# Graph attention with gathered keys and values: GpSimd copies each gather's index column itself and waits for the weighting of V per pair of steps

## The chip, the cores and the metric

One core of one Trainium2 chip. The metric is the device time of one execution in microseconds (us). The kernel before took 1655.04 us, the median of three runs (1653.73 to 1656.75).

## What is computed

The reference is one layer of a graph network on 3125 nodes with 256 features and 50,000 directed edges sorted by destination. Cut to what matters here:

```
q, k, v = layernorm(x) @ Wq.T + bq, ... Wk, bk, ... Wv, bv      # 8 heads of 32
sim[e, h]  = q[dst[e], h] . k[src[e], h] / sqrt(32)
attn       = softmax of sim over the edges that share dst
agg[n]     = sum over edges e with dst[e] = n of attn[e] * v[src[e]]
x1 = x + agg @ Wo.T + bo + linear_attention(layernorm(x))
x2 = x1 + mixture_of_8_experts(layernorm(x1))
```

The change lies in the edge attention, in how the rows of k and v of the source nodes come to be on the core.

## The kernel before, in words

The kernel runs in stages: tables of edges and projections (to about 180 us), linear attention (to about 262 us), edge attention (to about 1300 us), output projection and routing, and the eight experts. Keys and values are written to one table in DRAM, `kv_d`, with a row of 520 numbers for each node: 256 of k, then 8 heads of 32 of v and a one.

**The edge attention** (`attention`) works on 416 steps of 128 edges, one edge to a partition, in 26 chunks of 16 steps (`U = 16`). In each chunk:

- GpSimd issues 16 gathers, one per step (L839): an indirect DMA reads for each of the 128 edges the row of `kv_d` of its source node, some 266 KB, into `slot[par][:, u, :]`. The column of 128 indices comes from `m.idx[:, par, u]`. There are two slot buffers, one for even and one for odd chunks. Two steps make a pair, and each of the 8 pairs has a semaphore, `arrived`.
- In the body of chunk n, TensorE spreads q to the edges (`spread_q`, L1036), VectorE multiplies by k (`at_prod`, L975, one instruction for each of the 8 pairs, after `arrived` of that pair) and reduces (`at_sc`, L896). Between these VectorE does the chain of the segmented maximum of chunk c = n - 1 (scans L914 to L950, `at_pT` L953), whose result ScalarE exponentiates and TensorE turns into `at_pp`.
- Then comes the weighting of V of chunk c: VectorE multiplies the v half of the slot by the weights (`at_pv`, L1010, once per pair, 8 in all, semaphore `pv_made`), TensorE sums by destination node (`at_pa`, L1093, semaphore `summed`, once per pair), and VectorE adds the sums of the pair two before into `agg` (L967). The `at_pv` of pair g waits until `summed` covers pair g - 2. When the 8 are through, the body of the next chunk begins.

**What sets the order around the change.** The slot of chunk c can be filled for chunk c + 2 once its `at_pv` has read it. ScalarE stages the indices: for each quarter q of the chunk (4 steps) `stage` (L844 to L848) waits for the second `at_pv` of that quarter and copies four columns of `m.src_e` into `m.idx`, semaphore `idx_ready`. GpSimd waits once per quarter (L836 to L838) for `idx_ready` and again for `pv_made`, then issues four gathers. Each engine has its own queue in program order, and nothing else is on GpSimd's in this stage. The first two chunks are gathered by `gather_chunk` (L526), so that the loop of L830 issues the gathers of 24 chunks, 384 in all. On ScalarE the same queue holds `hots` (L854, L858), which makes the matrix that `at_pa` uses, and four small steps of the chain. SyncE loads one 500 KB table per chunk (`at_locrow`).

Of the kernel before, what the change touches and what calls it, by code (L numbers as in the profile page):

```python
# [18 lines left out]
ACT = mybir.ActivationFunctionType  # L19
# [14 lines left out]
U = 16  # L34
# [30 lines left out]
def at(t, i):  # L65

    if isinstance(i, int):
        return t[:, i]
    a = t[:, bass.ds(i, 1)]
    return a.squeeze(1)  # L70


def wait(eng, sem, value):

    if isinstance(value, int) and value <= 0:
        return
    eng.wait_ge(sem, value)
# [445 lines left out]
def gather_chunk(pool, m, par, slot):  # L523

    for u in range(U):
        pool.indirect_dma_start(slot[:, u, :], None, m.kv_d,  # L526
                                bass.IndirectOffsetOnAxis(ap=m.src_e[:, par, u:u + 1].bitcast(U32), axis=0)).then_inc(m.sem.arrived[par * 8 + u // 2], 16)
# [218 lines left out]
def attention(nc, m):  # L746
# [5 lines left out]
    with ExitStack() as ctx:  # L752
# [35 lines left out]
        S = m.sem  # L788
# [4 lines left out]
        def rounds(eng, body):  # L793


            body(0, None, 1, 0, 0)
            body(1, 0, 2, 1, 0)
            with eng.Fori(1, CH // 2 - 1) as k:
                body(2 * k, 2 * k - 1, 2 * k + 1, 0, k)
                body(2 * k + 1, 2 * k, 2 * k + 2, 1, k)  # L800
            body(CH - 2, CH - 3, CH - 1, 0, CH // 2 - 1)
            body(CH - 1, CH - 2, None, 1, CH // 2 - 1)
            body(None, CH - 1, None, 0, CH // 2)
# [7 lines left out]
        with nc.Block() as block:  # L811
            @block.sync
            def _(sp):
                def body(n, c, nxt, par, turn):
                    if n is not None:
                        wait(sp, S.hotT_made, n)
                        sp.dma_start(locrow[:, :], loc_c[bass.ds(n, 1), :].to_broadcast([TT, U * 128])).then_inc(S.loc_in, 16)
                rounds(sp, body)

            @block.gpsimd  # L820
            def _(pool):
                pool.memset(one[:], 1.0).then_inc(S.at_const, 1)
                pool.memset(row[:], -RESET).then_inc(S.at_const, 1)
                pool.memset(rowb[:], -RESET).then_inc(S.at_const, 1)
                pool.memset(fall2[:], 1.0).then_inc(S.at_const, 1)

                pool.iota(sign[:, 0:1], pattern=[[0, 1]], base=1, channel_multiplier=-2, allow_small_or_imprecise_dtypes=True).then_inc(S.at_const, 1)
                pool.iota(sign[:, 1:2], pattern=[[0, 1]], base=0, channel_multiplier=1, allow_small_or_imprecise_dtypes=True).then_inc(S.at_const, 1)
                gather_chunk(pool, m, 1, slot[1])
                with pool.Fori(1, CH // 2) as k:  # L830
                    for par in range(2):
                        for u in range(U):
                            if u % 4 == 0:

                                pool.wait_ge(S.idx_ready, 8 * k + 4 * par + u // 4 - 7)
                                pool.nop(nofuse=True)  # L836
                                pool.wait_ge(S.pv_made, U * k + U // 2 * par + u // 2 + 2 - U)
                                pool.nop(nofuse=True)  # L838
                            pool.indirect_dma_start(slot[par][:, u, :], None, m.kv_d,  # L839
                                                    bass.IndirectOffsetOnAxis(ap=m.idx[:, par, u:u + 1].bitcast(U32), axis=0)).then_inc(S.arrived[par * 8 + u // 2], 16)  # L840

            @block.scalar
            def _(act):
                def stage(c, par, q):  # L844

                    r = slice(4 * q, 4 * q + 4)
                    act.wait_ge(S.pv_made, U // 2 * c + 2 * q + 2)
                    act.activation(m.idx[:, par, r], at(m.src_e, c + 2)[:, r], ACT.Copy).then_inc(S.idx_ready, 1)  # L848

                def hots(c, g):  # L850

                    wait(act, S.hot_made, 4 * c + g)
                    for u in range(4 * g, 4 * g + 4):
                        last = act.activation(habs[:, u % 4, :], m.iota_w[:, :], ACT.Abs, bias=at(m.nloc_e, c)[:, u:u + 1])  # L854
                    last.then_inc(S.hot_abs, 1)
                    act.wait_ge(S.hot_abs, 4 * c + g + 1)
                    wait(act, S.summed, U // 2 * c + 2 * g - 2)
                    act.activation(hot[:, 4 * (g % 2):4 * (g % 2) + 4, :], habs[:, :, :], ACT.Relu, bias=m.one_col[:, 0:1],  # L858
                                   scale=-1.0).then_inc(S.hot_made, 1)

                def body(n, c, nxt, par, turn):
                    if c is None:
                        return

                    act.activation(bst[:, :], at(m.edge_any, c), ACT.Copy)
                    act.activation(bwd[:, :], at(m.bwd, c), ACT.Copy).then_inc(S.chain_act, 1)
                    hots(c, 0)

                    act.wait_ge(S.chain_pe, CHAIN_PE * c + PE_ENDS)
                    act.activation(row[:, :, :, 1:U + 1], pc[0:1, 128:384].rearrange("p (a h i) -> p a h i", a=2, h=H), ACT.Copy).then_inc(S.chain_act, 1)  # L870
                    hots(c, 1)
                    act.wait_ge(S.chain_pe, CHAIN_PE * c + PE_ENDS_BACK)
                    act.activation(rowb[:, :, :, 0:U], pc[0:1, 128:384].rearrange("p (a h i) -> p a h i", a=2, h=H), ACT.Copy).then_inc(S.chain_act, 1)
                    act.wait_ge(S.chain, CHAIN * c + FALL_CAP)
                    act.activation(fall2[0:1, :], fall[:, :], ACT.Exp, scale=float(HD) ** -0.5).then_inc(S.chain_act, 1)
                    act.wait_ge(S.chain, CHAIN * c + SHIFT)
                    act.activation(pT[:, :], pT[:, :], ACT.Exp, scale=float(HD) ** -0.5).then_inc(S.chain_act, 1)
                    for q in range(4):
                        if n is not None:
                            stage(c, 1 - par, q)  # L880
                        if q < 2:
                            hots(c, q + 2)
                rounds(act, body)

            @block.vector
# [830 lines left out]
```

## Time and profile before

| | |
|---|---|
| median of 3 runs | 1655.04 us |
| the profiled execution | 1656.82 us |
| its span in the trace | 1655.1 us (1.7 us lie around it) |
| TensorE busy | 65% |
| VectorE busy | 62% |
| GpSimd busy | 33% |
| ScalarE busy | 25% |
| granted TensorE clock, mean | 0.777 of full speed |

How to read it: no engine is busy for more than two thirds of the span, so the time is set by waits between engines and not by the amount of work of one. The stage that the change touches runs from 311 to about 1278 us. The profile is that of one execution; a time in it is told from the start of the span.

### The profile page before, as it was taken

The page shows a single profiled execution, that of the slowest core. Times are in us where ns is not written, and L with a number is a line of the kernel's source. Part 1 is how long each engine was busy: PE and PEld are TensorE (multiplying, and loading weights), DVE is VectorE, ACT ScalarE, POOL GpSimd, SP SyncE. Part 2 cuts the span into 40 slices and gives each one's busy share as a digit, 9 for nine tenths or more (in the row PEclk, how much of TensorE's full clock was granted, in tenths as well). Part 3 has the DMA queues.
Part 4 walks back from the last instruction along what each step waited for, and adds up shares of the span by engine and source line. Part 5 has one row for each costly group of instructions (what it writes and reads, how often), then busy time and mean ns, then how long its engine had stood idle before and what let it go on. Part 6 is the DMA issues. An engine that isn't in the chain of part 4 may idle for free. (4 is left out here: it accounts for less than half of the span.)

```text
span 1655.1 us, 21029 instructions
## 1 busy us (share of the span) xinstructions
PE 1074.3 (65%) x4109; PEld 700.9 (42%) x4110; DVE 1030.8 (62%) x2585; ACT 420.2 (25%) x1228; POOL 540.4 (33%) x625
## 2 busy tenths in 40 slices
PE   0499483556656565555565655565666784899996
PEld 0255252333333333333343433333343474567574
DVE  5399855666666566666666666666667753234343
ACT  1222251222222222222222222222223241131211
POOL 1244425234433333333344444433340000232321
PEclk9999755777777666777777777776767875899998
DMA  4422404344444444444444444444440135142420
GB/s 141 64 64 64 127 17 128 103 116 118 127 126 117 115 115 115 115 115 117 121 122 127 126 127 125 128 126 124 115 112 18 40 121 182 34 152 97 159 81 11
DMA packets 80756, 175.93 MB, mean 106 GB/s; under 512 B 11448, under 2 KB 46556, under 8 KB 80721
## 3 DMA queue, kind: packets, MB, share of 16 engines
q0 software_dynamic: 37568, 119.84, 26.0%
q1 hardware_dynamic: 43153, 55.69, 10.5%
q8 instruction: 14, 0.23, 0.1%
q14 instruction: 21, 0.17, 0.0%
HBM read 158.45 MB, written 20.83 MB: 108 GB/s over the span
## 5 line engine op out<-in xcount | busy, mean ns | idle before, releaser
L1093 PE MATMUL at_pa<-at_pv,at_hot 128*125 128x264 f32 x832 | 326.7, 539 | 228.3 <-DVE agg L967 125.9
L1093 PEld LDWEIGHTS at_pa<-at_pv,at_hot 128*125 128x125 f32 x832 | 195.5, 256 | 330.6 <-issue 250.2
L1036 PE MATMUL at_pq<-q,at_hotT 125*128 x1248 | 235.4, 333 | 81.2 <-DVE at_prod L975 58.1
L839 POOL DMA_INDIRECT slot<-kv_d,idx x192 | 182.0, 948 | 301.8 <-ACT idx L848 247.9
L839 POOL DMA_INDIRECT at_slot<-kv_d,idx x192 | 182.0, 948 | 293.6 <-ACT idx L848 240.7
L1036 PEld LDWEIGHTS at_pq<-q,at_hotT 125*128 125x128 bf16 x1248 | 143.5, 115 | 168.3 <-issue 114.8
L967 DVE TENSOR_TENSOR agg<-agg,at_pa 125x264 f32 x416 | 176.7, 425 | 32.9 <-remote 6.2
L1010 DVE TENSOR_TENSOR at_pv<-at_slot,at_pp 128x528 f32<-128x528 f32 x104 | 71.9, 702 | 126.3 <-remote 64.2
L1010 DVE TENSOR_TENSOR at_pv<-slot,at_pp 128x528 f32<-128x528 f32 x104 | 71.8, 701 | 125.7 <-remote 94.1
L896 DVE TENSOR_REDUCE at_sc<-at_prod 128x16 f32<-128x512 f32 x208 | 139.3, 670 | 0.0
L854 ACT ACTIVATE at_habs<-iota_w,nloc_e 128x125 f32<-128x125 f32 x416 | 131.2, 387 | 0.2 <-issue 0.2
L848 ACT ACTIVATE idx<-src_e 128x4 int32 (+1 forms) x100 | 20.6, 206 | 390.0 <-DVE at_pv L1010 382.9
L1537 PE MATMUL xp<-slot,hm 128*128 128x256 f32 (+1 forms) x512 | 112.4, 380 | 0.9 <-ACT hm L1449 0.8
L1528 PE MATMUL xp<-hT,slot 128*128 128x489 f32 x256 | 109.4, 586 | 0.8 <-ACT hT L1441 0.8
L1537 PEld LDWEIGHTS xp<-slot,hm 128*128 128x128 f32 (+1 forms) x512 | 94.2, 185 | 17.5 <-ACT hm L1449 1.6
L1492 DVE TENSOR_TENSOR y<-xp,b 128x256 f32<-128x256 f32 (+1 forms) x32 | 13.6, 425 | 138.0 <-PE xp L1537 137.4
L858 ACT ACTIVATE at_hot<-at_habs,one_col 128x500 f32<-128x500 f32 x104 | 74.1, 713 | 75.9 <-PE at_pa L1093 62.4
L1471 POOL DMA_INDIRECT out<-yb,node_s x32 | 32.6, 1019 | 167.2 <-DVE yb L1504 167.2
L1449 ACT ACTIVATE hm<-xp,b 128x489 f32<-128x489 f32 x64 | 42.9, 670 | 163.9 <-PE xp L1528 163.0
L975 DVE TENSOR_TENSOR at_prod<-at_pq,at_slot 128x512 f32<-128x512 f32 x104 | 70.9, 682 | 15.7 <-DVE at_sc L896 8.5
L975 DVE TENSOR_TENSOR at_prod<-at_pq,slot 128x512 f32<-128x512 f32 x104 | 71.1, 683 | 15.2 <-PE at_pq L1036 6.7
L1528 PEld LDWEIGHTS xp<-hT,slot 128*128 128x128 f32 x256 | 49.8, 195 | 56.2 <-issue 52.2
(303 smaller groups left out, 1482.2 us busy)
## 6 DMA issues: line engine op xcount, KB each, us to landing
slot<-in_w SPq DMA_DIRECT2D x16, 1024.0 KB
at_locrow<-loc_d SPq DMA_DIRECT2D x26, 500.0 KB
kv_d<-vst SPq DMA_DIRECT2D x25, 128.9 KB
base<-in_x SPq DMA_DIRECT2D x5, 625.0 KB
kv_d<-kst SPq DMA_DIRECT2D x25, 125.0 KB
row_d<-base SPq DMA_DIRECT2D x5, 625.0 KB
out<-base SPq DMA_DIRECT2D x5, 625.0 KB
row_d<-q SPq DMA_DIRECT2D x5, 625.0 KB
```

The costliest lines, as they stand in the source:

```text
L839: pool.indirect_dma_start(slot[par][:, u, :], None, m.kv_d, bass.IndirectOffsetOnAxis(ap=m.idx[:, par, u:u + 1].bitcast(U32), axis=0)).the ...
L854: last = act.activation(habs[:, u % 4, :], m.iota_w[:, :], ACT.Abs, bias=at(m.nloc_e, c)[:, u:u + 1])
L858: act.activation(hot[:, 4 * (g % 2):4 * (g % 2) + 4, :], habs[:, :, :], ACT.Relu, bias=m.one_col[:, 0:1], scale=-1.0).then_inc(S.hot_made, 1)
L896: dve.tensor_reduce(sc[:, :, 2 * j:2 * j + 2].rearrange("p h i -> p i h"), prod[:, j % 2, :, :].rearrange("p i (h d) -> p i h d", h=H), X, ...
L967: dve.tensor_tensor(dst, dst, pa[u % 4][:, 0:H * VW].rearrange("p (h c) -> p h c", h=H), ALU.add).then_inc(S.added, 1)
L975: dve.tensor_tensor(prod[:, j % 2, :, :], pq[j % 2][:, :].rearrange("p (i d) -> p i d", i=2), slot[par][:, 2 * j:2 * j + 2, 0:D], ALU.mult ...
L1010: dve.tensor_tensor(pv[:, 2 * (g % 2):2 * (g % 2) + 2, :, :], slot[1 - par][:, two, D:KV].rearrange("p i (h c) -> p i h c", h=H), spread(p ...
L1036: mm = pe.matmul(pq[j % 2][:, (u % 2) * D:(u % 2 + 1) * D], hotT[:, u, :], at(m.q3, window)[:, part, :], start=(part == 0), stop=(part == 2))
L1093: mm = pe.matmul(pa[u % 4][:, 0:H * VW], hot[:, u % 8, :], pv[:, u % 4, :, :].rearrange("p h c -> p (h c)"), start=True, stop=True)
L1449: act.activation(hm[:, f, 0:CAP], p1[f % 2][:, 0:CAP], ACT.Relu, bias=at(b1, e)[:, f:f + 1]).then_inc(S.hm_made, 1)
L1528: mm = pe.matmul(p1[f % 2][:, 0:CAP], w1[par][:, c, f * 128:(f + 1) * 128], hT[par][:, c, 0:CAP], start=(c == 0), stop=(c == 1))
L1537: mm = pe.matmul(p2[i % 2][0:sizes[i], 0:D], hm[:, f, 128 * i:128 * i + sizes[i]], w2[par][:, f, :], start=(f == 0), stop=(f == FC - 1))
```

## The change

ScalarE's staging of indices is gone. GpSimd itself copies one column of 128 indices ahead of each gather, waits for that copy by a semaphore, and then issues the gather. It waits for `pv_made` once per pair of steps instead of once per four: before steps u and u + 1 it needs the `at_pv` of just that pair.

```
@@ GpSimd, the loop over pairs of chunks
                         for u in range(U):
-                            if u % 4 == 0:
-                                pool.wait_ge(S.idx_ready, 8 * k + 4 * par + u // 4 - 7)
+                            if u % 2 == 0:
+                                pool.wait_ge(S.pv_made, U * k + U // 2 * par + u // 2 + 1 - U)
                                 pool.nop(nofuse=True)
-                                pool.wait_ge(S.pv_made, U * k + U // 2 * par + u // 2 + 2 - U)
-                                pool.nop(nofuse=True)
+                            pool.tensor_copy(m.idx[:, par, u:u + 1], at(m.src_e, 2 * k + par)[:, u:u + 1]).then_inc(S.idx_ready, 1)
+                            pool.wait_ge(S.idx_ready, 2 * U * k + U * par + u + 1 - 2 * U)
+                            pool.nop(nofuse=True)
                             pool.indirect_dma_start(slot[par][:, u, :], None, m.kv_d, ...)
@@ ScalarE
-                def stage(c, par, q):
-                    r = slice(4 * q, 4 * q + 4)
-                    act.wait_ge(S.pv_made, U // 2 * c + 2 * q + 2)
-                    act.activation(m.idx[:, par, r], at(m.src_e, c + 2)[:, r], ACT.Copy).then_inc(S.idx_ready, 1)
...
-                    for q in range(4):
-                        if n is not None:
-                            stage(c, 1 - par, q)
-                        if q < 2:
-                            hots(c, q + 2)
+                    for g in range(2, 4):
+                        hots(c, g)
```

## Rows read from the trace of the kernel before

**Rows 1.** Waits between 311 and 1255 us: engine line, released by: total us, times, longest.

```profile
ACT idx L848 <- DVE at_pv L1010: 375.9, 56, 11.9
POOL slot L839 <- ACT idx L848: 247.9, 23, 30.6
DVE at_pv L1010 <- remote: 158.3, 34, 7.0
```

**Rows 2.** Timeline of one chunk, VectorE and TensorE: start, length, instruction, idle before.

```profile
707.51 1.31 DVE L1010 TENSOR_TENSOR at_pv<-slot,at_pp 128x528 f32<-128x528 f32 x2
...
715.08 0.70 DVE L1010 TENSOR_TENSOR at_pv<-slot,at_pp 128x528 f32<-128x528 f32 x1
...
716.74 1.16 PE L1093 MATMUL at_pa<-at_pv,at_hot 128*125 128x264 f32 x4
...
720.78 0.70 DVE L1010 TENSOR_TENSOR at_pv<-slot,at_pp 128x528 f32<-128x528 f32 x1 [4.10 <-remote]
...
727.22 0.70 DVE L1010 TENSOR_TENSOR at_pv<-slot,at_pp 128x528 f32<-128x528 f32 x1 [4.83 <-remote]
...
729.09 0.69 DVE L975 TENSOR_TENSOR at_prod<-at_pq,slot 128x512 f32<-128x512 f32 x1 [0.24 <-issue]
...
741.84 0.69 DVE L975 TENSOR_TENSOR at_prod<-at_pq,slot 128x512 f32<-128x512 f32 x1
...
746.63 1.31 DVE L1010 TENSOR_TENSOR at_pv<-at_slot,at_pp 128x528 f32<-128x528 f32 x2
```

**Rows 3.** The same timeline, ScalarE's index copies and GpSimd's gathers.

```profile
708.96 0.21 ACT L848 ACTIVATE idx<-src_e 128x4 int32 x1 [4.00 <-DVE at_pv L1010]
...
710.08 0.95 POOL L839 DMA_INDIRECT slot<-kv_d,idx  x1 [15.35 <-ACT idx L848]
...
711.33 0.95 POOL L839 DMA_INDIRECT slot<-kv_d,idx  x1 [0.30 <-issue]
...
723.86 0.95 POOL L839 DMA_INDIRECT slot<-kv_d,idx  x1 [0.30 <-issue]
...
729.15 0.95 POOL L839 DMA_INDIRECT slot<-kv_d,idx  x1 [4.34 <-ACT idx L848]
...
732.91 0.95 POOL L839 DMA_INDIRECT slot<-kv_d,idx  x1 [0.30 <-issue]
```

**Rows 4.** DMA traffic from 723 to 743 us, 40 slices of 0.5 us.

```profile
GB/s 183 200 258 175 258 183 208 216 8 0 0 0 0 0 0 108 100 316 117 158 266 92 225 266 208 233 42 0 0 0 0 0 0 0 0 0 0 0 0 0
```

**Rows 5.** The gathers' line: count, length min/median/max (ns), first and last start.

```profile
L839 POOL DMA_INDIRECT at_slot<-kv_d,idx x192: 943/949/958, 352.9 to 1241.7; - x192
```

**Rows 6.** Timeline of VectorE in the first chunk's weighting and in the 25th's.

```profile
311.40 1.31 DVE L1010 TENSOR_TENSOR at_pv<-slot,at_pp 128x528 f32<-128x528 f32 x2
...
1255.28 1.31 DVE L1010 TENSOR_TENSOR at_pv<-slot,at_pp 128x528 f32<-128x528 f32 x2
...
1266.47 0.70 DVE L1010 TENSOR_TENSOR at_pv<-slot,at_pp 128x528 f32<-128x528 f32 x1
```

**Rows 7.** GpSimd's groups by line: names, shapes, count, busy us, mean ns, idle before.

```profile
L424 POOL COPY xr<-xn 125x256 f32 (+1 forms) x25 | 10.0, 398 | 49.4 <-PE pt L505 49.4
L212 POOL TENSOR_SCALAR_AFFINE_SELECT ident<-ident 128x128 f32<-128x128 f32 x1 | 0.3, 294 | 0.2 <-POOL ident L210 0.2
L210 POOL MEMSET ident<- 128x128 f32 x1 | 0.2, 195 | 0.0
L215 POOL IOTA iota_p<- 128x1 f32 x1 | 0.1, 128 | 0.0
L1706 POOL MEMSET const-float32-1.0<- 128x1 f32 x1 | 0.1, 100 | 0.0
```

**Rows 8.** Timeline: an indirect DMA of GpSimd that had to wait for VectorE.

```profile
1442.56 0.43 DVE L1504 TENSOR_TENSOR yb<-y_lo,hb 128x256 f32<-128x256 f32 x1
...
1443.80 1.00 POOL L1471 DMA_INDIRECT out<-yb,node_s  x1 [2.52 <-DVE yb L1504]
```

**Rows 9.** Timeline of GpSimd: the gather right behind an iota, with no wait between.

```profile
263.45 0.97 POOL L526 DMA_INDIRECT at_slot<-kv_d,src_e  x1 [0.16 <-issue]
```

## The prediction

> **What bounds the kernel now.** I read the busy shares first: no engine is over two thirds, so waits set the time, and the change touches only the stage from 311 to 1278 us. Next the waits of that stage [rows 1]. Two look like the target of the change: ScalarE's index copy waits 375.9 us for at_pv, and GpSimd waits 247.9 us (and nearly as much again for the other slot) for that copy. Neither is what ends a chunk. The one that costs time is the third: VectorE, which paces the stage, waits 158.3 us ahead of at_pv for something that the view calls remote.
>
> The timeline of one chunk says what that is. The first at_pv starts at 707.51, the next chunk's at 746.63, a period of 39.1 us [rows 2]. From 311.40 to 1255.28 there are 24 such periods, 943.9 us, 39.33 on average [rows 6]; these 24 are the ones whose chunk issues gathers. The eighth at_pv starts at 727.22, 19.7 us into the chunk, after an idle 4.83. By the code it needs only the sums of pair 5, and their four matmuls began at 716.74 and take 1.16 us [rows 2]. So TensorE's work was done nine microseconds before its signal was acted on. GpSimd had issued 12 gathers without a pause, 1.25 us apart, the last at 723.86 [rows 3]. The traffic they cause falls to nothing in the slice from 727.0 to 727.5 [rows 4], which is when the eighth at_pv starts. In the 25th chunk, after the last gather of the stage (the line's last start is 1241.7 [rows 5]), the eighth at_pv starts 11.2 us after the first (1266.47 - 1255.28 [rows 6]). I read it so: **while a dense train of gathers runs, TensorE's signals reach VectorE late**, and a chunk with gathers loses 8.5 us to it. That the transfers are the cause is inferred, not shown.
>
> After the eighth at_pv come the first at_prod at 729.09 (1.9 us later), the last at 741.84, and the next at_pv at 746.63 [rows 2]. The body is 17.5 us long, 4.8 of it behind the last at_prod. The last gather starts at 732.91 [rows 3], its traffic ends at about 736.1 [rows 4], 3.2 us later, and 5.7 us before that at_prod. Arrivals are not late today. Without the held signals a chunk would need 11.2 + 1.9 + 17.5 = 30.6 us.
>
> **The change, part by part.**
>
> *ScalarE loses four copies of 0.21 us per chunk* [rows 3] and the waits ahead of them. It idles for most of a chunk, and the hot matrices behind the copies are made before they are needed. Worth nothing in itself: the idle time of ScalarE covers it. If that cover were gone it would be 0.8 us per chunk.
>
> *The first gather starts earlier.* Now it starts 2.57 us after the first at_pv (710.08 against 707.51 [rows 2, 3]): it waits for two at_pv and the index copy. In the new kernel the first at_pv releases it (0.70), then GpSimd starts its copy. The step from an own instruction to one waiting on it is 0.2 in [rows 7] (affine select behind the memset); I take 0.16. Then the copy and the step from copy to gather, both priced next.
>
> *Each gather gets a copy and a wait ahead of it.* This is the large term. Four pieces per gather:
> - the gather itself, 0.95 us [rows 3, 5];
> - from the end of a gather to the start of the copy: no row shows a compute instruction behind a gather. Bounds 0 and the 0.30 between two gathers [rows 3]. A gather behind a compute instruction starts 0.16 after it [rows 9], so about half of the 0.30 belongs to the gather that follows; I take 0.10.
> - the copy of 128x1: no row has it. A memset of that size is 0.10 and an iota 0.13. The affine select of 128x128, which reads as well as writes, is 0.294 against 0.195 for the memset, so 0.10 for the read; 0.20 in sum [rows 7]. Bounds 0.13 and 0.40, the latter the copy of 125x256.
> - from the end of the copy to the start of the gather. A gather that follows another without waiting hides its start-up; one that must wait shows it. The yb is ready at 1442.56 + 0.43, the indirect DMA that waits for it starts at 1443.80: 0.81 [rows 8]. After the index copy it is 0.91 (708.96 + 0.21 to 710.08 [rows 3]), with two waits in a row. I take 0.79, nearest to the single wait; bounds 0.78 and 0.91.
>
> Sum: 0.95 + 0.10 + 0.20 + 0.79 = **2.04 us from gather to gather, against 1.25 now**. The bounds give 1.86 and 2.56. The wait per pair for at_pv sits in the queue while the gather before it is still being generated, and at_pv runs well ahead of the gathers, so it costs nothing; if that cover went, each of the 8 waits would show some 0.1 us.
>
> In one sentence apart: the Trainium skill ("DMA: Bandwidth & Descriptors", section on the anatomy of a SWDGE DMA) gives about 50 ns for the sequencer's dispatch, which by itself would make the cadence 1.30 and this change nearly free; the 0.81 of [rows 8] speaks against it, and I go by the row.
>
> *The new period.* First gather at 0.70 + 0.16 + 0.20 + 0.79 = 1.85. The sixteenth 15 x 2.04 = 30.6 later, at 32.45; its data are in after 3.2 (35.65). The last at_prod waits for them, and the next chunk's first at_pv comes 4.8 later: **40.45 us**, against 39.33. So arrival, hidden today with 5.7 us to spare, becomes what is late next. For this the dense train must have gone, and with it most of the hold: at one gather of about 266 KB per 2.04 us the traffic is 130 GB/s where it is some 210 in the train of [rows 4], and falls idle between gathers. The forecast bears a good deal of remaining hold: the eighth at_pv may come as late as 20.9 (35.65 less 12.75 from first to last at_prod, less 1.9) and cost nothing.
>
> *Total.* 24 x 40.45 = 970.8 against 943.9, so +26.9. On the profiled execution (1656.82, of which 1.7 lie outside the span) that is 1683.7; the median of the runs stands 1.8 lower, so **1682**. Everything outside these 24 periods is unchanged.
>
> **The rivals.**
> - *GpSimd's cadence is under the break-even.* The period equals today's at (39.33 - 1.85 - 8.0) / 15 = 1.965 us. With the low bounds (gap 0, copy 0.13, step 0.78) the cadence is 1.86, the first gather at 1.77; by my guess an idle DMA lands in 2.7 instead of 3.2, and the period is 1.77 + 27.9 + 2.7 + 4.8 = 37.2: 1604. For it: only 0.075 us separates my sum from the break-even. Against: it needs two of three guesses at their low ends.
> - *The hold stays whole.* Signals held until GpSimd's traffic pauses. Then seven pairs, 14 gathers, go out before the eighth at_pv: 1.85 + 13 x 2.04 + 3.2 = 31.6, next at_pv at 31.6 + 1.9 + 17.5 = 51.0, 11.7 x 24 = 281 more: 1936. It decides once the eighth at_pv is later than 20.9. For it: I don't know the cause. Against: the sixth at_pv (715.08) follows without idle time though gathers have run since 710.08; only the seventh (4.10 idle) and the eighth are late [rows 2, 3], so it takes a dense train.
> - *The step from copy to gather is hidden* (the rule of the page): the cadence is today's 1.25 plus the copy, 1.45. If signals pass freely, the period is 1.85 + 21.75 + 8.0 = 31.6, which gives 1655 - 7.7 x 24 = 1470. If the train is still dense enough to hold them, the eighth at_pv is at 1.85 + 13 x 1.45 + 3.2 = 23.9, 4.2 later than now: 1756.
> - *The change does nothing* because GpSimd waits for at_pv anyway: it would need a cadence unchanged by the copy. No row allows that.
>
> **How the numbers follow.** About 0.2% either way (3.3 us) is what a measurement of this kernel can tell from no change. Forecast (arrival bound, cadence 1.97 to 2.2): 0.64, of which 0.07 fall within the 3.3 us. Cadence under 1.96: 0.22. Whole hold: 0.08. Hidden step: 0.03 with signals free, 0.03 with them held. Faster 0.22 + 0.03 = 0.25, same 0.07, slower 0.68. A tenth of a microsecond of cadence is 36 us of time. The range runs from a cadence of 1.86 to one of 2.24: 1615 to 1755. The forecast's own range is 1655 to 1745.
>
> **What the profile would show.** The gathers' starts 2.04 apart with a 128x1 COPY of about 0.20 ahead of each; at_prod, now released by a DMA or "remote" for its later pairs; the eighth at_pv 11 to 20 us into the chunk; hardly any idle time ahead of at_pv; the DMA traffic spread over 35 of 40 us. Wrong would be: cadence under 1.96 (then faster), at_pv still idle for over 5 us per chunk (then much slower), or a period that doesn't follow the sixteenth gather.

## The result, and the profile after

| | before | after |
|---|---|---|
| median | 1654.38 us (4 runs) | 1672.86 us (4 runs, 1671.07 to 1676.05) |
| profiled execution | 1656.82 us | 1672.57 us, span 1670.9 |
| VectorE, TensorE busy | 62%, 65% | 62%, 62% |
| GpSimd busy | 33% | 38% |

The change costs time: the ratio is 1.0117, 95% interval 1.009 to 1.0144, or 18.5 us between the medians. The forecast was 1682, and slower with a chance of 0.68.

The chain of waits from 311 to 1280 us shows what the chunk now waits for (engine and line, what released it: us in total, times, longest us):

```profile
POOL idx L837 <- DVE at_pv L1002: 221.6, 24, 31.0
...
DVE at_prod L967 <- DMA at_slot<-kv_d,idx: 124.2, 62, 4.1
DVE at_prod L967 <- DMA slot<-kv_d,idx: 119.2, 60, 4.1
...
DVE at_pv L1002 <- PE at_pa L1085: 44.6, 33, 1.7
```

The 158.3 us of at_pv for "remote" [rows 1] have no successor here. In their place stand 243 us of at_prod waiting for gathered rows, a wait that the list of before does not have. ScalarE's line with 375.9 us is gone with its copies, and that gave nothing, as it should: it was never the wait that ended a chunk.

VectorE's timeline of one chunk (start, length, instruction, idle before it), to be held against [rows 2]:

```profile
713.80 1.31 DVE L1002 TENSOR_TENSOR at_pv<-slot,at_pp 128x528 f32<-128x528 f32 x2
716.78 0.70 DVE L1002 TENSOR_TENSOR at_pv<-slot,at_pp 128x528 f32<-128x528 f32 x1 [1.67 <-PE at_pa L1085]
...
725.01 0.69 DVE L1002 TENSOR_TENSOR at_pv<-slot,at_pp 128x528 f32<-128x528 f32 x1
...
726.86 0.69 DVE L967 TENSOR_TENSOR at_prod<-at_pq,slot 128x512 f32<-128x512 f32 x1 [0.24 <-PE at_pq L1028]
...
744.82 0.69 DVE L967 TENSOR_TENSOR at_prod<-at_pq,slot 128x512 f32<-128x512 f32 x1 [2.02 <-DMA slot<-kv_d,idx]
...
748.75 0.69 DVE L967 TENSOR_TENSOR at_prod<-at_pq,slot 128x512 f32<-128x512 f32 x1 [2.51 <-DMA slot<-kv_d,idx]
...
753.53 1.31 DVE L1002 TENSOR_TENSOR at_pv<-at_slot,at_pp 128x528 f32<-128x528 f32 x2
```

The eighth at_pv comes 11.2 us into the chunk (725.01 - 713.80) where it came at 19.7. Those 8.5 us are given back in the body, where the later pairs wait for their rows, and a little more with them: the period is 39.7 us here. GpSimd's timeline of the same chunk is the reason:

```profile
714.73 0.18 POOL L837 COPY idx<-src_e 128x1 int32 x1 [8.23 <-DVE at_pv L1002]
715.69 0.97 POOL L840 DMA_INDIRECT slot<-kv_d,idx  x1 [0.78 <-POOL idx L837]
716.68 0.19 POOL L837 COPY idx<-src_e 128x1 int32 x1
717.65 0.97 POOL L840 DMA_INDIRECT slot<-kv_d,idx  x1 [0.78 <-DVE at_pv L1002]
...
745.20 0.97 POOL L840 DMA_INDIRECT slot<-kv_d,idx  x1 [0.78 <-POOL idx L837]
```

Each gather starts 1.955 us after the one before it, against 1.25 [rows 3], and the sixteenth starts 31.4 us into the chunk. The last at_prod follows it by 3.55, the next at_pv that by 4.78: 39.7 in sum, which is the period. The groups by line agree (busy us, mean ns; the gather of the other slot reads 974 ns):

```profile
L840 POOL DMA_INDIRECT slot<-kv_d,idx x192 | 187.3, 976 | 155.1 <-issue 74.4
...
L837 POOL COPY idx<-src_e 128x1 int32 x384 | 76.0, 198 | 224.6 <-DVE at_pv L1002 221.6
```

The traffic of 723 to 743 us, in slices of 0.5 us, is a comb with one tooth to a gather, where [rows 4] have solid trains and long gaps:

```profile
GB/s 108 158 266 0 100 216 216 0 133 216 183 0 133 266 133 0 116 275 142 0 133 283 117 0 133 266 133 8 133 291 100 50 125 308 50 58 83 366 25 92
```

For the whole stage, VectorE in the first chunk's weighting and in the 25th's:

```profile
314.13 1.31 DVE L1002 TENSOR_TENSOR at_pv<-slot,at_pp 128x528 f32<-128x528 f32 x2
...
1275.25 1.31 DVE L1002 TENSOR_TENSOR at_pv<-slot,at_pp 128x528 f32<-128x528 f32 x2
```

The 24 periods take 961.1 us, 40.05 on average, against 943.9 and 39.33 [rows 6]: 17.2 more. The stage begins 2.7 later, and what lies behind the 25th at_pv is 4.2 shorter; the sum, 15.7, is the difference of the two profiled executions (1672.57 - 1656.82). Where those two small terms come from I have not looked into.

Twenty periods are between 39.2 and 40.1, and four are 41.6 to 42.0. In each of those four one gather starts 2 us late:

```profile
767.25 0.97 POOL L840 DMA_INDIRECT at_slot<-kv_d,idx  x1 [2.84 <-issue]
```

2.84 of idle time where nearly all others have 0.78 (eleven have 0.89). The four are the 98th, 182nd, 266th and 350th of the loop's 384 gathers, 84 apart, and the same numbers come late in most of the kernels below.

### The profile page after: what moved, and what is told of

It reads as the page before. It is cut to its first block and busy times, and to the rows that moved or that the text cites. A ratio compares the mean times of both kernels' runs of the same rounds, so it can differ in the third digit from the quotient of the medians.

```text
span 1670.9 us, 22289 instructions
## 1 busy us (share of the span) xinstructions
PE 1039.4 (62%) x4109; PEld 672.8 (40%) x4110; DVE 1029.9 (62%) x2585; ACT 397.9 (24%) x1128; POOL 626.9 (38%) x1009
## 3 DMA queue, kind: packets, MB, share of 16 engines
q1 hardware_dynamic: 43153, 55.69, 10.5%
## 5 line engine op out<-in xcount | busy, mean ns | idle before, releaser
L1085 PE MATMUL at_pa<-at_pv,at_hot 128*125 128x264 f32 x832 | 286.8, 485 | 46.6 <-DVE at_pv L1002 20.6
L1028 PEld LDWEIGHTS at_pq<-q,at_hotT 125*128 125x128 bf16 x1248 | 134.1, 107 | 307.0 <-issue 257.1
L840 POOL DMA_INDIRECT slot<-kv_d,idx x192 | 187.3, 976 | 155.1 <-issue 74.4
L840 POOL DMA_INDIRECT at_slot<-kv_d,idx x192 | 187.1, 974 | 153.5 <-issue 78.8
L1085 PEld LDWEIGHTS at_pa<-at_pv,at_hot 128*125 128x125 f32 x832 | 176.6, 231 | 137.3 <-issue 69.1
L959 DVE TENSOR_TENSOR agg<-agg,at_pa 125x264 f32 x416 | 176.5, 424 | 26.9 <-DVE agg L959 6.3
L837 POOL COPY idx<-src_e 128x1 int32 x384 | 76.0, 198 | 224.6 <-DVE at_pv L1002 221.6
L1047 PE MATMUL at_pp<-ident,at_pT 128*128 128x128 f32 x26 | 12.4, 475 | 184.1 <-ACT at_pT L872 184.1
L1002 DVE TENSOR_TENSOR at_pv<-at_slot,at_pp 128x528 f32<-128x528 f32 x104 | 71.6, 698 | 24.3 <-PE at_pa L1085 22.9
```

The source lines that it names most:

```text
L837: pool.tensor_copy(m.idx[:, par, u:u + 1], at(m.src_e, 2 * k + par)[:, u:u + 1]).then_inc(S.idx_ready, 1)
L840: pool.indirect_dma_start(slot[par][:, u, :], None, m.kv_d, bass.IndirectOffsetOnAxis(ap=m.idx[:, par, u:u + 1].bitcast(U32), axis=0)).the ...
L959: dve.tensor_tensor(dst, dst, pa[u % 4][:, 0:H * VW].rearrange("p (h c) -> p h c", h=H), ALU.add).then_inc(S.added, 1)
L1002: dve.tensor_tensor(pv[:, 2 * (g % 2):2 * (g % 2) + 2, :, :], slot[1 - par][:, two, D:KV].rearrange("p i (h c) -> p i h c", h=H), spread(p ...
L1028: mm = pe.matmul(pq[j % 2][:, (u % 2) * D:(u % 2 + 1) * D], hotT[:, u, :], at(m.q3, window)[:, part, :], start=(part == 0), stop=(part == 2))
L1085: mm = pe.matmul(pa[u % 4][:, 0:H * VW], hot[:, u % 8, :], pv[:, u % 4, :, :].rearrange("p h c -> p (h c)"), start=True, stop=True)
```

## The experiments

My theory after the result, **A**: the cadence at which GpSimd issues gathers sets the period in two ways. The sixteenth gather sets when the last rows arrive, and a dense cadence holds TensorE's signals back. The change trades the second for the first. Rivals are named in the expectations. Below, where nothing else is said, the change is kept and the three lines ahead of the gather are replaced. "Before" was measured again with each set of runs (1654.8, 1649.45 and 1652.39 us), and ratios are against that. An overview, with the times within a chunk counted from its first at_pv. Left out are chunks with the late gather, and the first and the last two of the 24, which are up to 4 us shorter in some kernels. Where the spacings are uneven, the mean of a chunk's fifteen is given:

| kernel | us from gather to gather | eighth at_pv | period | median us | ratio |
|---|---|---|---|---|---|
| one copy per chunk | 1.25, in a train of 14 | 21.8 to 22.0 | 41.0 to 41.5 | 1699.04 | 1.0273 |
| before | 1.25, in a train of 12 and one of 4 | 19.6 to 19.8 | 39.0 to 39.6 | about 1652 | 1 |
| before, half rows | the same | 19.5 to 19.6 | 38.8 to 39.2 | 1649.74 | 1.0002 |
| copy one gather ahead | 1.33 | 16.4 to 20.1 | 37.5 to 41.4 | 1652.45 | 0.9971 |
| one copy per four | 1.39 mean | 13.5 to 15.5 | 37.5 to 39.5 | 1632.11 | 0.9905 |
| ahead, with a filler | 1.43 mean | 13.5 to 14.9 | 37.2 to 39.7 | 1625.65 | 0.9853 |
| one copy per three | 1.49 mean | 11.4 to 12.2 | 36.6 to 36.8 | 1582.54 | 0.9593 |
| one copy per pair | 1.59 mean | 10.7 to 11.2 | 34.0 to 34.4 | 1537.05 | 0.9287 |
| the same, first pair early | 1.59 mean | 10.5 to 11.6 | 33.6 to 34.1 | 1528.21 | 0.9248 |
| the change | 1.955 | 10.5 to 11.6 | 39.4 to 40.0 | 1672.86 | 1.0117 |
| the change, two copies | 2.05 | 10.8 to 11.2 | 41.1 to 41.4 | 1711.04 | 1.0345 |
| before, paced | 1.955 | 10.6 to 11.5 | 40.4 to 40.9 | 1695.92 | 1.0285 |

**One copy per pair of gathers.**

```
-    pool.tensor_copy(m.idx[:, par, u:u + 1], ...[:, u:u + 1]).then_inc(S.idx_ready, 1)
-    pool.wait_ge(S.idx_ready, 2 * U * k + U * par + u + 1 - 2 * U)
+    if u % 2 == 0:
+        pool.tensor_copy(m.idx[:, par, u:u + 2], ...[:, u:u + 2]).then_inc(S.idx_ready, 1)
+        pool.wait_ge(S.idx_ready, 16 * k + 8 * par + u // 2 + 1 - 16)
```

> One copy of two index columns and one wait for each pair of gathers. Theory A (the chunk is paced by GpSimd's train, and TensorE's signals are held only in a dense train): a pair takes 2 x 0.97 + 0.30 + 0.20 + 0.79 = 3.23 us, the sixteenth gather starts at 1.9 + 7 x 3.23 + 1.27 = 25.8, the period is 25.8 + 3.55 + 4.75 = 34.1 us, 24 x 6 = 143 us less than the changed kernel: 1530 us. Theory B (signals are held while any train runs at more than one gather per 2 us): the eighth at_pv comes at 22.6 + 3.2 = 25.8, the period is 45.2 us: 1797 us.

Measured: 1537.05 us, ratio 0.9287 [0.9253, 0.9321]. Run once more unchanged later (below) it gave 1537.44. GpSimd's timeline of a chunk of that second run:

```profile
727.00 0.18 POOL L838 COPY idx<-src_e 128x2 int32 x1 [8.67 <-DVE at_pv L1003]
727.97 0.97 POOL L841 DMA_INDIRECT slot<-kv_d,idx  x1 [0.79 <-POOL idx L838]
729.25 0.94 POOL L841 DMA_INDIRECT slot<-kv_d,idx  x1 [0.30 <-issue]
730.18 0.20 POOL L838 COPY idx<-src_e 128x2 int32 x1
731.16 0.97 POOL L841 DMA_INDIRECT slot<-kv_d,idx  x1 [0.78 <-POOL idx L838]
...
751.80 0.95 POOL L841 DMA_INDIRECT slot<-kv_d,idx  x1 [0.30 <-issue]
```

And VectorE's:

```profile
726.07 1.31 DVE L1003 TENSOR_TENSOR at_pv<-slot,at_pp 128x528 f32<-128x528 f32 x2
...
736.88 0.70 DVE L1003 TENSOR_TENSOR at_pv<-slot,at_pp 128x528 f32<-128x528 f32 x1
...
755.46 0.69 DVE L968 TENSOR_TENSOR at_prod<-at_pq,slot 128x512 f32<-128x512 f32 x1 [1.91 <-DMA slot<-kv_d,idx]
...
760.24 1.31 DVE L1003 TENSOR_TENSOR at_pv<-at_slot,at_pp 128x528 f32<-128x528 f32 x2
```

The second gather of a pair follows at 1.28 and the next pair's first at 1.91, 3.19 for two. The eighth at_pv is not held (10.8 us in), the sixteenth gather starts at 25.7, the last at_prod 3.7 later, the next at_pv 4.8 after that: 34.2, from the same three terms as the change's 39.7. Half of the waits on a copy that was just issued are gone, and with them 5.7 us of the train (31.4 to 25.7). Both parts of theory A hold here, and this kernel is faster than before and than the change.

**The copy one gather ahead.** Two copies at the start of a chunk, then the copy for gather u + 1 ahead of gather u, with a wait for copy u alone.

```
-    pool.tensor_copy(m.idx[:, par, u:u + 1], ...).then_inc(S.idx_ready, 1)
+    for v in ((0, 1) if u == 0 else (u + 1,) if u + 1 < U else ()):
+        pool.tensor_copy(m.idx[:, par, v:v + 1], ...).then_inc(S.idx_ready, 1)
```

> The copy for step u + 1 is issued ahead of gather u, so that the wait is for a copy that is long done. Both theories: the step from copy to gather no longer shows, the cadence falls from 1.96 to 0.97 + 0.20 + 0.16 = 1.33 us. With no hold the period is the 30.6 us of VectorE's own work: 1446 us. With the hold of a dense train the eighth at_pv waits for the fourteenth gather (1.9 + 13 x 1.33 + 3.2 = 22.4), period 41.8 us: 1715 us. I expect the latter, since 1.33 is nearly the 1.25 of the kernel before.

Measured: 1652.45 us, ratio 0.9971 [0.9938, 1.0005]. The same number of copies as in the change, and yet (GpSimd, a chunk that begins at 782.35):

```profile
785.22 0.20 POOL L838 COPY idx<-src_e 128x1 int32 x1
785.58 0.97 POOL L841 DMA_INDIRECT slot<-kv_d,idx  x1 [0.16 <-POOL idx L838]
786.54 0.20 POOL L838 COPY idx<-src_e 128x1 int32 x1
786.90 0.97 POOL L841 DMA_INDIRECT slot<-kv_d,idx  x1 [0.15 <-POOL idx L838]
```

The gather starts 0.16 after the copy ahead of it, as it did behind the iota [rows 9], not 0.78. So the 0.78 is the price of waiting for a result that has only just been asked for, not of a copy in the queue: cadence 1.33. And at 1.33 the hold is back, on VectorE:

```profile
795.83 0.70 DVE L1003 TENSOR_TENSOR at_pv<-slot,at_pp 128x528 f32<-128x528 f32 x1 [4.07 <-remote]
801.72 0.70 DVE L1003 TENSOR_TENSOR at_pv<-slot,at_pp 128x528 f32<-128x528 f32 x1 [4.28 <-remote]
```

The eighth at_pv comes 19.4 us in here (16.4 to 20.1 over the chunks), less than the 22.4 that I had expected for a hold: the signal need not wait for the end of the train. In one chunk the late gather broke the train at its sixth gather, and the eighth at_pv came at 10.8; the idle time then stood in the body, where at_prod waited 6.2 us for "remote". What the kernel gains in cadence it loses in held signals.

**One copy of all 16 columns per chunk.** The cadence of before (1.25), with the change's waits per pair.

```
-    pool.tensor_copy(m.idx[:, par, u:u + 1], ...[:, u:u + 1]).then_inc(S.idx_ready, 1)
+    if u == 0:
+        pool.tensor_copy(m.idx[:, par, 0:16], ...[:, 0:16]).then_inc(S.idx_ready, 1)
```

> One copy of all 16 columns by GpSimd behind the first at_pv, then gathers at the old cadence of 1.25 us with the wait per pair of the changed kernel. This is the change without its slow train. Theory A: the hold is back, the eighth at_pv waits for the fourteenth gather (1.9 + 13 x 1.25 + 3.2 = 21.4), period 40.8 us, 1690 us. Rival C (the hold came from ScalarE's staging or the wait per four steps, not from the train): no hold, period near 30.6 us, 1446 us.

Measured: 1699.04 us, ratio 1.0273 [1.0218, 1.0327]; the eighth at_pv at 21.9, the period 41.2. From the waits:

```profile
DVE at_pv L1003 <- remote: 201.7, 38, 9.0
```

Within 0.6% of A's 1690, so neither ScalarE's staging nor the wait per four was what held before: the rival falls. The hold is longer than before because 14 gathers now go out before GpSimd has to wait for a held at_pv, where it was 12: the two more are 2.5 us and the earlier start gives 0.65 back, 1.9 in sum, and the eighth at_pv is 2.2 later (21.9 against 19.7).

**A second copy ahead of each gather**, to a scratch column, everything else as changed.

```
+    pool.tensor_copy(pace[:, u:u + 1], at(m.src_e, 2 * k + par)[:, u:u + 1]).then_inc(S.idx_ready, 1)
     pool.tensor_copy(m.idx[:, par, u:u + 1], ...).then_inc(S.idx_ready, 1)
```

> The changed kernel with a second 128x1 copy (into a scratch column) ahead of each gather, no further wait. If the train sets the period, each gather is 0.19 us later than the one before it than now, 16 x 0.19 = 3.0 us per chunk and 24 x 3.0 = 73 us: 1746 us. If VectorE or another engine set it, no change: 1673 us.

Measured: 1711.04 us, ratio 1.0345 [1.03, 1.039], 38 more than the change. The expected 1746 rested on a second copy adding its full 0.19; the timeline shows that the two overlap:

```profile
740.83 0.20 POOL L838 COPY at_pace<-src_e 128x1 int32 x1
740.96 0.18 POOL L839 COPY idx<-src_e 128x1 int32 x1
741.91 0.97 POOL L842 DMA_INDIRECT slot<-kv_d,idx  x1 [0.78 <-POOL idx L839]
```

The second starts 0.13 after the first and ends 0.11 after it, so the cadence grows by 0.10 only. 15 x 0.10 x 24 = 36 us, and the first gather is 0.12 later (3 us over the stage): with the measured size, the train's price is what A says.

**Before, with a paced train.** Staging by ScalarE and waits per four stay; GpSimd copies a column to scratch and waits for it ahead of each gather.

```
+    pool.tensor_copy(pace[:, u:u + 1], at(m.src_e, 2 * k + par)[:, u:u + 1]).then_inc(S.paced, 1)
+    pool.wait_ge(S.paced, 2 * U * k + U * par + u + 1 - 2 * U)
     pool.indirect_dma_start(slot[par][:, u, :], None, m.kv_d,
```

> The kernel before, with ScalarE's staging and the waits per four steps as they were, and only a copy into a scratch column with a wait for it ahead of each gather, so that the gathers go out at the pace of the changed kernel. Theory A: no hold (the eighth at_pv about 11 us into the chunk), the first gather at about 2.9, period 2.9 + 15 x 1.955 + 3.55 + 4.75 = 40.5 us, 24 x 1.2 = 28 us more than the kernel before: 1683 us, 10 us above the changed kernel. Rival C (the change of staging freed the signals): at_pv still held, to 31 us into the chunk, and well over 1800 us.

Measured: 1695.92 us, ratio 1.0285 [1.0259, 1.0312]; 0.8% above the 1683 expected, since the period is 40.65 and, with the late gather, 42.8. VectorE and the first gather of a chunk:

```profile
722.51 1.31 DVE L1014 TENSOR_TENSOR at_pv<-slot,at_pp 128x528 f32<-128x528 f32 x2
...
733.78 0.70 DVE L1014 TENSOR_TENSOR at_pv<-slot,at_pp 128x528 f32<-128x528 f32 x1
```

```profile
725.49 0.97 POOL L843 DMA_INDIRECT slot<-kv_d,idx  x1 [0.78 <-POOL at_pace L840]
```

No hold (eighth at_pv at 11.3); the first gather 3.0 us in. So pacing alone removes the hold, and this takes the change apart: the paced train costs 46 us by the medians (1695.92 against 1649.45) and 40 by the 24 periods of the two traces (983.7 against 943.9), and the release by the first at_pv without ScalarE in between gives 23 back (961.1 us for the 24 periods; the first gather at 1.9 instead of 3.0, 1.1 x 24 = 26).

**Before, with gathers of half a row.** The loop's gathers bring 256 numbers instead of 520, and from other addresses: the v half is left out, and the rows are not those of the source nodes. Number and form of the gathers are the same.

```
-    pool.indirect_dma_start(slot[par][:, u, :], None, m.kv_d,
+    pool.indirect_dma_start(slot[par][:, u, 0:D], None, m.kv_half,
```

> The kernel before, with the 24 chunks' gathers reading rows of 256 numbers instead of 520 (through a view of the same table, so that the contents are not those of the nodes, and the v half of the slots keeps the first two chunks' rows): the same number of gathers at the same cadence, half the traffic. If the amount of traffic holds TensorE's signals, the hold is gone and the period falls to about 30.6 us: 1450 us. If issuing gathers on GpSimd at 1.25 us holds them, whatever they carry, the eighth at_pv stays at 19.7 and the time at 1655 us.

Measured: 1649.74 us, ratio 1.0002 [0.9991, 1.0012]. From the waits, and from the same chunk:

```profile
DVE at_pv L1010 <- remote: 145.6, 33, 6.2
```

```profile
721.50 0.70 DVE L1010 TENSOR_TENSOR at_pv<-slot,at_pp 128x528 f32<-128x528 f32 x1 [4.58 <-remote]
727.17 0.71 DVE L1010 TENSOR_TENSOR at_pv<-slot,at_pp 128x528 f32<-128x528 f32 x1 [4.05 <-remote]
```

The windows of the stage (PE clock, DMA share and GB/s at the end of the line) for this kernel:

```profile
311.00:1250.00 939.00, 556.50 (x2211) 356.46 (x2211) 630.09 (x1446) 240.79 (x721) 362.85 (x384) 0.73 0.22 66
```

and for one copy per pair (its second run):

```profile
312.00:1138.00 826.00, 519.40 (x2208) 326.55 (x2208) 627.27 (x1440) 219.53 (x624) 406.23 (x576) 0.72 0.48 138
```

66 GB/s and the hold is whole; 138 GB/s and there is none. In the chunk shown the train's traffic is at 0 GB/s from 726.5 us on, and the eighth at_pv starts at 727.17 all the same. It is not the bytes. What counts is how densely the gathers follow each other. Two readings of that remain, and no run here tells them apart: GpSimd's own issuing, or the 128 row transfers and the completion signals of each gather, which are as many at half the length.

**One copy per four gathers**, and **the copy one ahead with a filler copy**. Both were meant to issue a gather per 1.44 us on average, the one as bursts of four at 1.25, the other evenly; over a chunk's fifteen spacings it is 1.39 and 1.43.

```
+    if u % 4 == 0:
+        pool.tensor_copy(m.idx[:, par, u:u + 4], ...[:, u:u + 4]).then_inc(S.idx_ready, 1)
```

> One copy of four columns and one wait for it per four gathers, the wait for at_pv per pair as in the changed kernel. Four gathers take 4 x 0.97 + 3 x 0.30 + 0.20 + 0.79 = 5.77 us, a mean cadence of 1.44 in bursts of four. With no hold the sixteenth gather is at 1.9 + 17.3 + 3.8 = 23.0 and the period 31.3 us: 1465 us. If 1.44 on average is dense enough to hold the signals, as 1.33 was, it is 38 us or more: 1620 us or more. I expect the hold to appear in part of the chunks.

```
     # the copy one gather ahead, and behind it:
+    pool.tensor_copy(pace[:, u:u + 1], at(m.src_e, 2 * k + par)[:, u:u + 1]).then_inc(S.idx_ready, 1)
```

> The copy issued one step ahead, as in the run of that name, plus one more 128x1 copy per gather that nothing waits for closely. Cadence 1.33 + 0.11 = 1.44 us, evenly spaced. With no hold the sixteenth gather is at 2.0 + 15 x 1.44 = 23.6 and the period 31.9 us: 1480 us. If held as at 1.33: 38 us, 1640 us. Beside the run with four gathers in a burst it tells whether the mean rate or the length of a burst decides.

Measured: 1632.11 us, 0.9905 [0.9882, 0.9927], and 1625.65 us, 0.9853 [0.9833, 0.9874]. The eighth at_pv is at 13.5 to 15.5 and at 13.5 to 14.9: the bursts do hardly more harm than an even train of nearly the same mean. The late gather, a pause of 1.3 us here, now helps: where it falls on a chunk's tenth gather, the period is 34.1 and 35.7 us instead of 37.2 to 39.7.

**One copy per three gathers**, mean 1.49.

> One copy and one wait ahead of three gathers (the sixteenth alone): where between 1.44 and 1.61 us a gather does the hold set in? The spacings are two of 1.25 and one of 1.95, mean 1.48. Theory A (the train's mean rate counts, and the hold grows as the mean falls under 1.6): the 8th at_pv comes some 12 to 14 us into a chunk, a little under the 13.5 to 15 of the two kernels at 1.44; the 16th gather is issued at about 1.9 + 22.3 = 24.2, and the period is 36 to 38 with a hold in the weighting, or about 33 with none: 1570 to 1620, or 1510. Rival B (what counts is how many gathers stand 1.25 us apart without a copy among them, pairs being harmless): three in a row already hold, and the 8th at_pv comes at 15 or later, 1630 or more. If there is no hold at all, the threshold lies under 1.48, which the two kernels at 1.44 would bound from below, and the kernel is the fastest of all.

Measured: 1582.54 us, 0.9593 [0.957, 0.9616]: the time that A gave, and not the 1630 or more of rival B, but the hold sits elsewhere. In most chunks the weighting is nearly free (eighth at_pv at about 11.5), the sixteenth gather starts at 24.2, so arrival would allow 24.2 + 8.3 = 32.5, and the period is 36.7. The waits name the place:

```profile
DVE at_prod L968 <- remote: 63.0, 31, 3.6
```

TensorE and VectorE in the body of the chunk that begins at 679.3:

```profile
700.38 1.46 PE L1029 MATMUL at_pq<-q,at_hotT 125*128 x6 [2.78 <-DVE at_prod L968]
...
703.99 0.69 DVE L968 TENSOR_TENSOR at_prod<-at_pq,slot 128x512 f32<-128x512 f32 x1 [2.17 <-remote]
```

The matmuls end at 701.84, the at_prod that reads them starts 2.15 later. It is the same delay in another place: at_prod too waits for a signal of TensorE. With both places counted the loss falls as the spacing grows. At means of 1.39 and 1.43 the sixteenth gather starts at 22.9 and 23.3, so arrival would allow 31.2 and 31.6, and the period is 37.2 to 39.7: 6 to 8 us are lost. At 1.49 it is 4; at 1.59 none is seen.

**The first pair's copy early.** As one copy per pair, but each chunk's first pair is copied behind the last gather of the chunk before it; and beside it one copy per pair again.

```
     if u % 2 == 0:
-        pool.tensor_copy(m.idx[:, par, u:u + 2], ...).then_inc(S.idx_ready, 1)
+        if u:
+            pool.tensor_copy(m.idx[:, par, u:u + 2], ...).then_inc(S.idx_ready, 1)
 ...
+ # behind the last gather of a chunk
+ pool.tensor_copy(m.idx[:, 1 - par, 0:2], at(m.src_e, 2 * k + par + 1)[:, 0:2]).then_inc(S.idx_ready, 1)
```

> The kernel with a copy per pair of gathers, but the copy of each chunk's first pair is issued behind the last gather of the chunk before it, so that the first gather waits for the first at_pv alone. Theory A (the train sets the period from the first gather to the 16th, then 3.5 us of landing and 4.8 us from the last at_prod to the next at_pv): the first gather starts 1.5 instead of 1.9 us into a chunk, all others as much earlier, and 24 periods are each 0.4 us shorter: 10 us less than the kernel with the copy per pair, about 1527. Rival B (at 34 us TensorE and VectorE pace the chunk already, the train no longer does): no difference, 1537.

> The kernel with a copy per pair of gathers once more, unchanged, on the same chip as the one that copies each chunk's first pair early, so that the two stand side by side: 1537 again, within 0.3%.

Measured: 1528.21 us (1524.18 to 1529.31), 0.9248 [0.9227, 0.9269], against 1537.44 (1535.67 to 1537.75), 0.9307 [0.9288, 0.9326]. 9.2 us less where A said 10. VectorE and GpSimd at the start of a chunk:

```profile
722.95 1.31 DVE L1006 TENSOR_TENSOR at_pv<-slot,at_pp 128x528 f32<-128x528 f32 x2
...
724.50 0.97 POOL L843 DMA_INDIRECT slot<-kv_d,idx  x1 [9.02 <-DVE at_pv L1006]
```

The first gather starts 1.55 us in, not 1.90. Even at a period of 33.9 the train paces the chunk, and this is the fastest kernel of the study.

## Why the prediction was right

- **What bounded the kernel before** was read rightly: at_pv held for TensorE's signals while a dense train runs. Before with a paced train shows it from one side (no hold), one copy per chunk from the other (hold back, and more of it). The trace also records when a semaphore rises, and there `summed` rises at 720.76 and 727.20 us in the chunk of [rows 2], 0.02 us before the seventh and the eighth at_pv start and 4 and 9 us after the matmuls of pairs 4 and 5. So the signal is late, and not VectorE's answer to it. The other way it is prompt: TensorE's sums of the last two pairs begin 1.04 us after their at_pv ends, in the median, before and in the change alike. The ends of matmuls are modelled in the profile, so whether TensorE finishes late or only its signal travels late stays open.
- **The reason given for it was wrong.** The text had the 12 gathers' transfers as the cause, by inference, and used it in the step "at one gather of about 266 KB per 2.04 us the traffic is 130 GB/s where it is some 210". The hold did go, but not for that: halving the bytes leaves it as it was. That step came out right only because bytes and cadence go together in the change.
- **The cadence** was the large term: 2.04 forecast, 1.955 measured. By pieces: gap to the copy 0.10, measured 0.01; gather 0.95, measured 0.97; copy 0.20, measured 0.19; step from copy to gather 0.79, measured 0.78. The gap between two gathers was divided by guess, and none of it belongs behind the gather. It alone is 0.09 x 15 x 24 = 32 us. It was inside the stated bounds.
- **The rest of the period**: first gather 1.85, measured 1.89. Landing 3.2, measured 3.55: that figure was the end of the traffic, and at_prod starts a little after it. From the last at_prod to the next at_pv 4.8, measured 4.75 to 4.78. With the mended cadence and landing the period is 1.89 + 29.3 + 3.55 + 4.8 = 39.5; 39.7 was seen, since a few spacings are 2.04 to 2.12. The guess of the first rival that an idle DMA lands in 2.7 has nothing for it: the last at_prod follows the sixteenth gather by 3.37 us or more in every chunk of the change.
- **The late gather** was not foreseen. Once gathers are the bound it costs 2 us in four chunks, 0.33 us per period. The trace of before shows it twice (1.6 us of idle time instead of 0.30). The second time it cost 0.4 us. The first time GpSimd paused for only 1.3 us after the twelfth gather, where it is 4.3 in other chunks, VectorE waited another 6.2 us for "remote" in the body, and that period was 43.4 us instead of 39.1. So 4 to 5 of the 8 us were in the time before as well.
- **The total**: 24 x 40.05 and not 24 x 40.45, 17.2 us and not 26.9. The forecast's period term was 10 us high, because errors partly cancel: the cadence gave 0.085 x 360 = 31 too much, the landing 8, the late gather 8 and a few wider spacings 5 too little. The measured cadence lies 0.01 under the break-even of the first rival (1.965) and outside the forecast's own 1.97 to 2.2. By the prediction's own sign of being wrong ("cadence under 1.96 (then faster)") the kernel should have been faster. It is slower because that break-even used the landing of 3.2: with 3.55 it is 1.94. The direction was right, but a mis-sized landing and the late gathers carried it, and that is luck in part.
- **Two small slips in the working.** A cadence of 2.2 gives 1740 and not the 1745 of the forecast's own range, and the 1604 of the first rival lies under the low end of the stated range, which was reckoned with a landing of 3.2. Neither changes the forecast.
- **The rivals.** The whole hold did not appear at 1.955. The rival with a hidden step was worked out for a cadence of 1.45 with a hold to the end of the train: 1756. It counted the 0.30 between two gathers in full beside the copy. The copy one ahead, at 1.33, shows that a hold is there but ends before the train does: 1652, and 1626 at 1.43 with the filler.
- **The step from copy to gather.** It is 0.78 or 0.79 in 368 of the 384 gathers of the change and as much in every kernel that waits for a copy just issued, and 0.15 where the copy waited for was issued one gather earlier. The row of the yb [rows 8] priced it rightly. In a sentence apart: the Trainium skill ("DMA: Bandwidth & Descriptors", anatomy of a SWDGE DMA) has about 50 ns for the dispatch, and the cadence of 1.30 estimated from it is near the 1.33 of the copy one ahead, but not what a gather behind a fresh wait shows.

## What to carry to other kernels

On GpSimd an indirect DMA that waited for the copy just ahead of it started 0.78 us after that copy, and 0.15 us where the copy had been issued one gather earlier. Look for such pairs in your own trace, and issue the producer one consumer earlier, or one producer for several consumers. When a stage's time is set by a train, write the period as first issue + spacings + landing + tail (what follows the last arrival), and try the spacing on both sides: here the best lay between a kernel that was too dense and one that was too sparse, 7.5% below the one and 8.6% below the other. And when a prediction comes true, test the cause all the same: this one was right with a wrong mechanism under it, and only the tests showed that the spacing of the gathers is a thing to tune.

## What the runs showed of the hardware that I had not expected

- While GpSimd issues indirect DMAs every 1.25 to 1.49 us, TensorE's signals reach VectorE late: idle times of 4 to 6 us ahead of an at_pv, 9.0 at the most. The loss per chunk was 8.5 us at 1.25, 6 to 8 at 1.39 and 1.43, 4 at 1.49, and none seen at 1.59 or more. It does not depend on the bytes (66 or 121 GB/s in the stage, the same hold). By what path it comes about is not settled: no run here looked for it.
- ScalarE's wait for TensorE's carries in the chain is told as "remote" too with one copy per three (177.2 us), and with one copy per pair it is told as TensorE's again (69.0 us). That suggests that TensorE's signals to ScalarE are late as well; no run was made for it.
- Two copies of 128x1 in a row on GpSimd overlap: 0.20 and 0.18 each, but 0.31 from the first's start to the second's end.
- Every 84th indirect DMA of the loop can start late: by 2.07 us where it waits for a fresh copy (idle 2.85 instead of 0.78), by 1.3 us where it does not (1.6 instead of 0.30). With dense trains some of the four don't show. The cause is not known.
